# Bilinear sampling weights: multiplied per token on VectorE and transposed, in place of spread by TensorE and multiplied after

### Which function is being tuned?

```python
wi = conv3x3(ln(x), w_offset) + b_offset            # 27 numbers per token
oy, ox, m = split(wi, 3); mask = sigmoid(m)          # 9 taps each
py, px = oy + base_y, ox + base_x
sampled = bilinear(ln(x), py, px) * mask             # 9 taps x 128 channels per token
x = x + einsum('bkcp,fck->bfp', sampled, filt)
t = x + sum_of_best_two_experts(softmax(ln(x) @ gate_w + gate_b), ln(x))
```

### Which lines change?

For each band VectorE now multiplies the masked x hats by the y hats with the token still on the partition: one fp32 operation of 128 x 900 with broadcast operands. TensorE transposes the nine 128 x 100 products in fp32, and ScalarE copies them from PSUM to S in three pieces. The bf16 split, its transposition, the spreading, the y copies and the multiplication from PSUM go, and so do their constants. The order of the band's work changes on each engine: TensorE samples the first three tiles before it projects the last band, gating and placing move one band back, and VectorE does the 128 x 900 product ahead of the placing. Before the bands, VectorE now makes two products between the offsets of the images.

```diff
-            def hi_part(b, par):
-                act.wait_ge(s.hat_ready, b + 1)
-                nc.scalar.activation(hat3[:, par, 0:TAPS, :, 0:WIN],
-                                     hat[:, par, :].rearrange("p (k yx j) -> p k yx j", k=TAPS, yx=2),
-                                     ACT.Copy).then_inc(s.hi_ready, 1)
-
-            def evacuate_hatT(b):
-                act.wait_ge(s.hatT_psum, b + 1)
-                nc.scalar.activation(hatT[:, :, :],
-                                     bank4b[0:2 * SLOT, 0:PAIRS * P].rearrange("r (i t) -> r i t", i=PAIRS),
-                                     ACT.Copy).then_inc(s.hatT_ready, 1)
-
-            def copy_y(b, par, u):
-                act.wait_ge(s.y_psum, b * 3 + u + 1)
-                at_least(act, s.S_ready, b * 3 + u - 1)
-                slot, n = (par + u) % 2, UNITS[u]
-                nc.scalar.activation(ysp[:, slot, 0:n], bank[slot][0:Q, 0:n], ACT.Copy).then_inc(s.y_ready, 1)
+            def copy_S(b, par, u):
+                at_least(act, s.samp_psum, (b - 1) * 3)
+                act.wait_ge(s.S_psum, b * 3 + u + 1)
+                n, c0 = UNITS[u], sum(UNITS[:u])
+                nc.scalar.activation(S[:, par, c0:c0 + n], bank[u][0:Q, 0:n], ACT.Copy).then_inc(s.S_ready, 1)
...
                     known = isinstance(b, int)
-                    if not known or 1 <= b:
-                        copy_y(b, par, 1)
-                    if not known or 1 <= b and b + 1 < BANDS:
-                        evacuate_hatT(b + 1)
+                    evacuate_samples(b, par, 0)
+                    if not known or b + 1 < BANDS:
+                        copy_S(b + 1, 1 - par, 0)
+                    evacuate_samples(b, par, 1)
                     if not known or b >= 2:
                         evacuate_tokens(b - 2, par)
-                    if not known or 1 <= b:
-                        copy_y(b, par, 2)
-                    if not known or 1 <= b and b + 2 < BANDS:
-                        hi_part(b + 2, par)
                     if not known or b + 1 < BANDS:
-                        copy_y(b + 1, 1 - par, 0)
-                    evacuate_samples(b, par, 0)
+                        copy_S(b + 1, 1 - par, 1)
+                        copy_S(b + 1, 1 - par, 2)
+                    evacuate_samples(b, par, 2)
                     if not known or b >= 1:
                         std_band(b - 1, 1 - par)
-                    evacuate_samples(b, par, 1)
-                    evacuate_samples(b, par, 2)
 
...
-                        hat[:, par, :].rearrange("p (k j) -> p k j", j=WIN),
-                        tent[:, par, :].rearrange("p (k j) -> p k j", j=WIN),
-                        mask[:, b, :, :].rearrange("p k yx -> p (k yx)").unsqueeze(2).broadcast_to([P, 2 * TAPS, WIN]),
+                        hat_x[:, par, :].rearrange("p (k j) -> p k j", j=WIN),
+                        tent[:, par, :].rearrange("p (k yx j) -> p k yx j", yx=2, j=WIN)[:, :, 1, :],
+                        mask[:, b, :, 1].unsqueeze(2).broadcast_to([P, TAPS, WIN]),
                         ALU.mult).then_inc(s.hat_ready, 1)
 
-            def multiply(b, par, u):
-                at_least(dve, s.samp_psum, (b - 1) * 3)
-                dve.wait_ge(s.y_ready, b * 3 + u + 1)
-                dve.wait_ge(s.x_psum, b * 3 + u + 1)
-                slot, n, c0 = (par + u) % 2, UNITS[u], sum(UNITS[:u])
-                nc.vector.tensor_tensor(S[:, par, c0:c0 + n], ysp[:, slot, 0:n], bank[2 + slot][0:Q, 0:n],
-                                        ALU.mult).then_inc(s.S_ready, 1)
+            def multiply(b, par):
+
+                at_least(dve, s.S_psum, (b - 1) * 3)
+                dve.wait_ge(s.hat_ready, b + 1)
+                nc.vector.tensor_tensor(
+                    product[:, par, :].rearrange("p (k jx jy) -> p k jx jy", jx=WIN, jy=WIN),
+                    tent[:, par, :].rearrange("p (k yx j) -> p k yx j", yx=2, j=WIN)[:, :, 0, :].unsqueeze(2).broadcast_to(
+                        [P, TAPS, WIN, WIN]),
+                    hat_x[:, par, :].rearrange("p (k j) -> p k j", j=WIN).unsqueeze(3).broadcast_to([P, TAPS, WIN, WIN]),
+                    ALU.mult).then_inc(s.product_ready, 1)
...
                     other = 1 - par
-                    place_rows(b - 4, par, 1)
+                    if known and b == SPLIT + 3:
+                        first_plan(0)
+                    if known and b == SPLIT + 5:
+                        turned(0)
+                    normalise(b - 2, par, (q + 2) % QUEUED)
+                    choose(b - 3, other, 0)
                     hats(b + 3, other, 0)
-                    if not known or b >= 1:
-                        multiply(b, par, 1)
-                    place_rows(b - 4, par, 2)
+                    choose(b - 3, other, 1)
                     hats(b + 3, other, 1)
-                    place_rows(b - 4, par, 3)
+                    choose(b - 3, other, 2)
                     hats(b + 3, other, 2)
-                    if not known or b >= 1:
-                        multiply(b, par, 2)
+                    choose(b - 3, other, 3)
+                    choose(b - 3, other, 4)
+                    choose(b - 3, other, 5)
                     if known and b == SPLIT + 3:
+                        for link in range(1, 6):
+                            first_plan(link)
+                    if known and b == SPLIT + 4:
                         for link in range(6, FIRST_LINKS):
                             first_plan(link)
+                    if not known or b + 2 < BANDS:
+                        multiply(b + 2, par)
+                    place_rows(b - 3, other, 0)
+                    place_rows(b - 3, other, 1)
+                    place_rows(b - 3, other, 2)
+                    place_rows(b - 3, other, 3)
                     residual(b - 1, other, 0)
-                    choose(b - 2, par, 0)
                     residual(b - 1, other, 1)
-                    choose(b - 2, par, 1)
                     residual(b - 1, other, 2)
-                    choose(b - 2, par, 2)
-                    place_rows(b - 3, other, 0)
-                    if not known or b + 1 < BANDS:
-                        multiply(b + 1, other, 0)
-                    choose(b - 2, par, 3)
-                    choose(b - 2, par, 4)
-                    choose(b - 2, par, 5)
-                    if known and b == SPLIT + 2:
-                        for link in range(6):
-                            first_plan(link)
-                    if known and b == SPLIT + 3:
-                        turned(0)
-                    normalise(b - 1, other, (q + 3) % QUEUED)
 
...
-            def transpose_hats(b, par):
-                pe.wait_ge(s.hat3_ready, b + 1)
-                if not isinstance(b, int) or b >= 4:
-                    pe.wait_ge(s.route, (b - 4) * 6 + 1)
-                if not isinstance(b, int) or b >= 5:
-                    pe.wait_ge(s.place_ready, b - 4)
-                for i in range(PAIRS):
-                    last = nc.tensor.transpose(bank4b[0:2 * SLOT, i * P:(i + 1) * P],
-                                               hat3[:, par, 2 * i:2 * i + 2, :, :].rearrange("p k yx r -> p (k yx r)"),
-                                               identb_sb[:, :])
-                last.then_inc(s.hatT_psum, 1)
-
-            def spread_taps(par, odd):
-
-                slot = (par + odd) % 2
-                for yx, arrived in ((0, s.y_psum), (1, s.x_psum)):
-                    first = GROUP * (2 * odd + yx)
-                    rows = slice(first, first + PARTS * WIN)
-                    nc.tensor.matmul(bank[2 * yx + slot][0:Q, 0:4 * P], spread_sb[rows, 0:Q],
-                                     hatT[rows, 0:4, :].rearrange("r i t -> r (i t)"),
-                                     start=True, stop=True).then_inc(arrived, 1)
-
-            def spread_hats(b, par):
-                pe.wait_ge(s.hatT_ready, b + 1)
-                at_least(pe, s.y_ready, b * 3)
-                at_least(pe, s.S_ready, b * 3)
-                settle(pe)
-                spread_taps(par, 0)
-                spread_taps(par, 1)
-
-            def spread_last(b, par):
-                pe.wait_ge(s.y_ready, b * 3 + 1)
-                pe.wait_ge(s.S_ready, b * 3 + 1)
-                settle(pe)
-                for yx, arrived in ((0, s.y_psum), (1, s.x_psum)):
-                    nc.tensor.matmul(bank[2 * yx + par][0:Q, 0:P], spread_sb[:, (1 + yx) * Q:(2 + yx) * Q], hatT[:, 4, :],
-                                     start=True, stop=True).then_inc(arrived, 1)
+            def turn_hats(b, par, u):
+
+                if u == 0:
+                    pe.wait_ge(s.product_ready, b + 1)
+                at_least(pe, s.S_ready, b * 3 - 2 + u)
+                for i in range(UNITS[u] // P):
+                    k = 4 * u + i
+                    last = nc.tensor.transpose(bank[u][0:Q, i * P:(i + 1) * P], product[:, par, k * Q:(k + 1) * Q],
```

(103 more changed lines are left out.)

### What does the profiler show before the change?

The page is one execution under the profiler, slowest core; times in us unless marked ns, Lnnn a source line. Parts: engine busy times, 40 slices in busy tenths (PEclk is TensorE's granted clock), DMA queues, the critical chain, the costliest instruction groups (busy, mean ns, idle before and its releaser), DMA issues.

```text
span 357.6 us, 10264 instructions
## 1 busy us (share of the span) xinstructions
PE 299.6 (84%) x2497; PEld 260.3 (73%) x2497; DVE 252.1 (70%) x1080; ACT 219.1 (61%) x627; POOL 210.3 (59%) x314
## 2 busy tenths in 40 slices
PE   0799929999999999999999989988679979999300
PEld 0345519888888889888988878887678979999300
DVE  2984244778888888888888888767557754565664
ACT  1145444767676676767676756658377656777722
POOL 5101322247767677777676666537776777777750
PEclk9999956999999999999999999999899999999755
DMA  7947802212222222222222322421325543334945
GB/s 200 280 158 279 356 32 87 81 73 94 91 94 88 99 88 101 95 85 98 92 95 94 99 86 85 106 74 50 80 82 97 132 129 107 97 101 105 387 177 176
DMA packets 34571, 44.08 MB, mean 123 GB/s; under 512 B 6492, under 2 KB 25951, under 8 KB 34400
## 3 DMA queue, kind: packets, MB, share of 16 engines
q1 hardware_dynamic: 27360, 33.65, 30.1%
q0 software_dynamic: 4320, 8.43, 7.2%
q10 hardware_dynamic: 2848, 1.51, 1.5%
HBM read 30.11 MB, written 13.91 MB: 123 GB/s over the span
## 4 chain that ended last, share of the span: by engine, by line
PE 73%; issue 8%; ACT 8%; DVE 4%; POOL 2%; ACTq 2%; DMA 1%; DVEq 1%; POOLq 0%
PE bank L1547 19%; PE bank L1537 18%; PE bank L1607 9%; PE bank L1599 8%; PE bank L1452 6%; ACT samp L791 6%; PE bank L1486 3%; PE bank L1591 2%; POOL result L637 2%; PE bank L1464 2%; PE bank L1440 1%; DMA y_more<-result 1%; PE bank L1561 1%; PE bank L1557 1%; PE bank L1475 1%
## 5 line engine op out<-in xcount | busy, mean ns | idle before, releaser
L637 POOL DMA_INDIRECT result<-y,rows_in x71 | 70.6, 995 | 23.5 <-issue 17.0
L1547 PE MATMUL bank<-filt_sb,samp 128*128 128x128 f32 x576 | 77.0, 282 | 4.5 <-ACT samp L791 3.9
L1537 PE MATMUL bank<-S,xwin 100*128 100x144 f32 x512 | 80.0, 307 | 0.0
L1547 PEld LDWEIGHTS bank<-filt_sb,samp 128*128 128x128 f32 x576 | 70.0, 193 | 9.4 <-ACT samp L791 8.3
L629 POOL DMA_INDIRECT routed<-payload,slot x64 | 63.3, 989 | 22.6 <-issue 15.7
L1537 PEld LDWEIGHTS bank<-S,xwin 100*128 100x128 f32 x512 | 69.4, 194 | 8.2 <-issue 7.3
L762 ACT ACTIVATE ysp<-bank 100x512 f32<-100x512 f32 (+1 forms) x96 | 46.6, 486 | 30.1 <-PE bank L1486 29.0
L981 DVE TENSOR_TENSOR S<-ysp,bank 100x512 f32<-100x512 f32 (+1 forms) x96 | 52.9, 552 | 12.7 <-ACT ysp L762 7.4
L816 ACT ACTIVATE hid<-bank,w_blk 128x128 f32<-128x128 f32 x142 | 44.4, 364 | 27.7 <-PE bank L1599 26.9
L791 ACT ACTIVATE samp<-bank 128x432 f32<-128x432 f32 (+1 forms) x96 | 47.1, 491 | 21.2 <-PE bank L1537 20.1
L613 POOL TENSOR_TENSOR rest<-hat 128x180 f32<-128x180 f32 x32 | 16.6, 519 | 61.7 <-ACT hat L748 61.7
(11 more groups left out here) (141 smaller groups left out, 448.4 us busy)
## 6 DMA issues: line engine op xcount, KB each, us to landing
xwin<-lines SPq DMA_DIRECT2D x64, 120.0 KB
xwin<-lines SPq DMA_DIRECT2D x32, 160.0 KB
rows_in<-routed SPq DMA_DIRECT2D x71, 64.5 KB, 2.0
w_all<-in_experts SPq DMA_DIRECT2D x4, 642.0 KB, 10.7
x<-in_x_tiles SPq DMA_DIRECT2D x1, 2048.0 KB, 11.5
wide<-result SPq DMA_DIRECT2D x4, 512.0 KB, 5.3
wide<-in_x_rows SPq DMA_DIRECT2D x3, 512.0 KB, 8.7
lines<-wide SPq DMA_DIRECT2D x3, 512.0 KB, 7.0
```

Source lines behind the costliest of these rows:

```text
L637: nc.gpsimd.indirect_dma_start(result, bass.IndirectOffsetOnAxis(rows_in[:, slot, C:C + 1].bitcast(U32), 0), y[:, slot, :], None, bounds_c ...
L1537: last = nc.tensor.matmul(bank[5 + (par + g) % 2][:, i * TAPS * TT:(i + 1) * TAPS * TT], xwin[:, q, t, :], weights[:, t], start=True, stop ...
L1547: last = nc.tensor.matmul(bank[7][:, 0:C], samp[:, par, j, :], filt_sb[:, order[j], :], start=(j == 0), stop=(j == TAPS - 1))
```

### How fast was the old version?

| what | before |
|---|---|
| median of 3 runs | 359.03 us |
| the profiled execution: its span | 357.6 us |
| busy PE, DVE, ACT, POOL (share of the span) | 84%, 70%, 61%, 59% |
| busy PE, DVE, ACT, POOL of each 10 us, mean from 75 to 245 us | 9.64, 8.39, 6.84, 6.77 us |
| one band in the steady stretch: token transposition at 100.43, next at 106.25 us | 5.82 us |
| granted TensorE clock from 75 to 245 us | 1.00 |

### What did the forecast say?

It took TensorE to set the pace before; new waits would make a band some 6.1 us against 5.8, losing 9 us over 30 bands, with about 2 us back at the start: 366 us, 8 times in 10 between 356 and 373.

### Faster or slower?

The kernel now needs 2.0% more time.

The kernel takes 365.86 us after the change (median of 4 runs, 364.61 to 366.28), against 358.65 us in the runs of before beside it: a ratio of 1.0196, with a 95% interval of 1.016 to 1.0232.

What follows compares the result with a forecast made beforehand.

Steps and rivals of the forecast that it cites:

- A loop of about 6.1 us, over the placing behind the product, the token transposition, the copies of S, the last samples and the deviation: Possible longer second loop per band: token transposition waits for placing, VectorE's band for ScalarE's deviation; summed to about 6.1 us.
- The product, put at near 1.05 us by the 685 ns of 512 elements: VectorE's new 900-element product, ahead of the placing in each band: claimed near 1.05 us.
- about level: TensorE's work per band: 0.94 us removed, perhaps 0.1 us of refilling too, against 1.05 to 1.2 us added.
- 0.3 us of idling for the copies of S: TensorE per band: copies delay the next sampling some 1.15 us, with about 0.85 us of work meanwhile; idles 0.3 us.
- The nine transpositions: New fp32 transpositions on TensorE per band: claimed some 1.05 to 1.2 us, from eight that took 1.09 us.
- the spreading, the last pair and the bf16 transpositions with their wait: Work leaving TensorE per band: 0.35, 0.19 and 0.40 us, claimed 0.94 us together.
- The 0.1 us allowed for the first ten projections: TensorE per band: perhaps 0.1 us of refilling after the wait for the last samples, saved besides the 0.94 us.
- The other way that it named: Both loops have slack, TensorE's work alone sets a band at 5.7 us: 354 us; faster by over 1% given 0.18.
- The other engines have slack: Band stage: TensorE sets the pace, busy 9.64 of each 10 us; what ScalarE, GpSimd and VectorE lose lies off the path.
- 30 bands lose 9 us: Whole band stage: some 6.1 us a band against 5.8, so 30 bands lose 9 us.
- the start gives back 2: Before the bands: without spreading and three multiplications, the start gives back about 2 us.

### Why was the prediction right, and where its steps failed?

**The forecast.** It said 366 us, slower by over 1%, with 6.1 us a band against 5.8. The kernel took 365.86 us, at 6.11 us a band in the steady stretch.

**The main cause.** VectorE's band, with a wait for ScalarE at its head, became the loop that sets the pace. After the change VectorE normalises, chooses experts, makes hats (the one-dimensional weights), multiplies 900 elements (1.10 us), places rows and adds the residual in one fixed order; its head waits 0.49 us for ScalarE's deviation (the standard deviation that the layer norm divides by). From the placing two ways lead back to that head. One goes over TensorE, whose token transposition waits for the placing behind the product, and over ScalarE's copies of S (the bilinear weights) and of the last samples: it measures 6.07 us in the chain that ended last. The other is VectorE's own residual and mean, and then the deviation: about 6.0 us, an estimate. Three edits, each of which shortens or opens VectorE's part and leaves TensorE's work as it is, bring the time back: with the normalising moved out of the head the kernel took 360.03 us (5.86 us a band), with 500 of the 900 elements multiplied 358.45 us (5.76 us), and with GpSimd's distances, which hold up VectorE's choice of experts, cut to one tap 360.93 us (5.82 us), all beside 359.04 us of before.

**A loop of about 6.1 us, over the placing behind the product, the token transposition, the copies of S, the last samples and the deviation: right, but not alone.** The chain runs that way. The product, put at near 1.05 us by the 685 ns of 512 elements, took 1.10 us; in proportion it would have been 1.20. Yet with the placing put ahead of the product, TensorE's wait for it vanished and the kernel still took 364.83 us, 6.09 us a band. VectorE's own band plus the deviation is a loop of about 6.0 us (6.11 us less the 0.1 us by which the wait at its head then shrank), and with the placing ahead it waited 0.10 us a band for TensorE's counts besides. The prediction did not have that loop.

**TensorE's own work "about level", so that 0.3 us of idling for the copies of S makes a band 6.1 us by itself: wrong.** That wait is there, 0.2 to 0.3 us a band. But with 500 of the 900 elements multiplied, where TensorE and the copies do all they did, a band took 5.76 us with the wait in it; so TensorE's work without it is near 5.5 us, an estimate from those two numbers, and not 5.8. Two terms account for most of the difference, by the starts of TensorE's operations, each a mean over 21 bands of before and of that run. The nine transpositions take 0.98 us, against a forecast of 1.05 to 1.2, and the spreading, the last pair and the bf16 transpositions with their wait, which they replace, took 1.06 us, against 0.94. And the sampling, which the forecast left as it was, fell from 2.24 to 2.08 us; why isn't shown. The 0.1 us allowed for the first ten projections came true (1.22 to 1.12 us), but the other eight rose from 0.89 to 0.98. The other way that it named, TensorE alone at 5.7 us a band, was thus nearly the floor, and it was VectorE that kept the kernel from it.

**"The other engines have slack": true of VectorE before the change, not after.** VectorE's busy time for 21 bands stayed the same, 104.67 us before and 104.49 after. It sets the pace because its work is now in one chain with a wait in it.

**30 bands lose 9 us and the start gives back 2, 7 us in all: the sum held, its terms not.** The medians differ by 7.2 us, the profiled executions by 5.2. In these, 21 bands lost 6.25 us and the last eight gained back 1 us. TensorE's first sampling started 2.7 us earlier (50.32 against 53.06 us), but at the third band nothing was left of that (77.25 against 77.21 us).

**What was left out.** GpSimd's distances against VectorE's choice of experts are worth 0.29 us a band, as much as the whole loss of 0.30 us: three operations of the choice took 361, 301 and 277 ns, and 256, 176 and 180 ns with the distances cut from 180 elements to 20. The prediction had no term for it. Without it the kernel ran at 5.82 us a band, so the other terms of the forecast's 6.1 us were too long by about as much. That the number came out was luck: two errors cancelled.

### What carries over to other kernels?

When a change takes work off the busiest engine, write down for each engine the order of one round and follow each wait until it comes back to its start: here a band's busy time stayed the same on VectorE and fell on ScalarE and GpSimd, but a round of 5.81 us became a loop of 6.11 us through VectorE. Compare busy times over the same number of rounds and not over the same time: 122 us held 21 bands before and 20 after. Here a wait at the head of VectorE's round that depends on the end of its last round lay on the path; moving one operation with slack behind other work (normalising behind the choice) took it out and won 0.25 us of 6.11. And check a loop by shortening one part of it alone: what doesn't answer may have a second loop of nearly equal length beside it, as the way over the placing had here (6.07 us, and about 6.0 by estimate).

### What did the runs show of the hardware that was not expected?

Some of VectorE's short operations stop while GpSimd works. Beside the distances of 0.49 to 0.52 us, one operation on 16 or fewer elements took 0.41 to 0.47 us instead of 0.16 to 0.17, and ended within 0.04 us of GpSimd's end, in 20 cases from 75 to 205 us. With the distances cut to 20 elements these operations took 0.18 us in the mean. Moving VectorE's order moved the victim: with the normalising late the running sum of the choices (L982) took 441 ns in the mean against 162; where it took 0.54 us, from 110.54 us, it ended with GpSimd's issue of an indirect DMA (110.06 us, 1.01 long).

The Trainium skill, page "SBUF — State Buffer", section "Who interferes with whom", says that a VectorE instruction with two inputs in SBUF contends with a GpSimd instruction that reads SBUF, that this contention is an exclusive lock, and that the order of issue decides who blocks. The trace agrees: the choice (L972, L978) has both inputs in SBUF, GpSimd's distances started first, and the long records end with them, at 112.50 against 112.46 us, and 118.72 against 118.69 us.

GpSimd itself lost little: its distances took 526 ns in the mean, against 503 ns before the change.
